# Routed experts: expert weights on the stationary side of gate and up, through a fixed buffer filled by VectorE

### What is the reference?

```python
logits = x @ gate_w
topk_ids = jnp.argmax(logits, axis=-1)
scores = jax.nn.sigmoid(jnp.max(logits, axis=-1))[:, None]
xs = x * scores
order = jnp.argsort(topk_ids)
g = _grouped_mm(xs[order], routed_gate_w, tokens_per_expert)
u = _grouped_mm(xs[order], routed_up_w, tokens_per_expert)
d = _grouped_mm(jax.nn.silu(g) * u, routed_down_w, tokens_per_expert)
routed_out = d[jnp.argsort(order)]
```

### Which lines change?

PE now multiplies with the weights stationary and x_t moving: four products of 128 columns each give gate and up already transposed, so that h is the stationary side of down as it stands. The weights come to PE from `w_cur`, a two-slot buffer that DVE fills by a copy of 128x512 from `w_gu`, with a register load of its own for each slot. The two transposes of h and ACT's copy of h_t are gone; the copy of x_t moves from DVE to ACT. PE's body works on the slots c + 2, c + 1 and c and loads one register, for down.

```diff
-        h_t = sb("h_t", [P, 2, MID0])
+        w_cur = sb("w_cur", [P, 2, 2 * MID0])
...
-            for c in (0, 1):
-                body(N8, c)
+            body(N8, 0)
...
-                for tile in (c - 2, c + 1):
-                    if slot_live(i, tile) and tile not in expert:
-                        expert[tile] = pe.value_load(slot_expert[0:1, ds(8 * i + tile, 1)], min_val=0,
-                                                        max_val=E0 - 1)
+                if slot_live(i, c) and c not in expert:
+                    expert[c] = pe.value_load(slot_expert[0:1, ds(8 * i + c, 1)], min_val=0, max_val=E0 - 1)
                 if slot_live(i, c + 2):
                     half, t = (c + 2) // 4 % 2, (c + 2) % 4
                     wait(pe, e_in[half], i, 16, 16 * ((c + 2) // 8 + 1), 16 * N8)
                     wait(pe, e_xt, i, 8, c + 1, SLOTS)
                     pe.transpose(ps[c % 2][:, 0:P], x_in[:, half, t, :], ident[:]).then_inc(e_t, 1)
-                if slot_live(i, c - 2):
-                    wait(pe, e_ht, i, 8, c - 1, SLOTS)
-                    wait(pe, e_y, i, 8, c - 3, SLOTS)
-                    for k in range(2):
-                        last = pe.matmul(ps[6 + c % 2][:, 0:P], h_t[:, c % 2, P * k:P * (k + 1)],
-                                         w_dn[:, ds(expert[c - 2], 1), k, :], start=(k == 0), stop=(k == 1))
-                    last.then_inc(e_dn, 1)
-                if slot_live(i, c - 1):
-                    wait(pe, e_h, i, 8, c, SLOTS)
-                    wait(pe, e_ht, i, 8, c - 2, SLOTS)
-                    for k in range(2):
-                        last = pe.transpose(ps[4 + (c - 1) % 2][:, P * k:P * (k + 1)],
-                                            h[:, (c - 1) % 2, P * k:P * (k + 1)], ident[:])
-                    last.then_inc(e_hps, 1)
                 if slot_live(i, c + 1):
                     wait(pe, e_h, i, 8, c, SLOTS)
+                    wait(pe, e_w, i, 8, c + 2, SLOTS)
                     wait(pe, e_xt, i, 8, c + 2, SLOTS)
-                    pe.matmul(ps[2 + (c + 1) % 2][:], x_t[:, (c + 1) % 2, :], w_gu[:, ds(expert[c + 1], 1), :],
-                              start=True, stop=True).then_inc(e_gu, 1)
+                    for m in range(4):
+                        last = pe.matmul(ps[2 + (c + 1) % 2][:, P * m:P * (m + 1)],
+                                         w_cur[:, (c + 1) % 2, P * m:P * (m + 1)], x_t[:, (c + 1) % 2, :],
+                                         start=True, stop=True)
+                    last.then_inc(e_gu, 1)
+                if slot_live(i, c):
+                    wait(pe, e_h, i, 8, c + 1, SLOTS)
+                    wait(pe, e_y, i, 8, c - 1, SLOTS)
+                    for k in range(2):
+                        last = pe.matmul(ps[6 + c % 2][:, 0:P], h[:, c % 2, P * k:P * (k + 1)],
+                                         w_dn[:, ds(expert[c], 1), k, :], start=(k == 0), stop=(k == 1))
+                    last.then_inc(e_dn, 1)
...
-                if slot_live(i, c - 1):
-                    wait(act, e_hps, i, 8, c, SLOTS)
-                    wait(act, e_dn, i, 8, c - 2, SLOTS)
-                    act.copy(h_t[:, (c - 1) % 2, :], ps[4 + (c - 1) % 2][:, 0:MID0]).then_inc(e_ht, 1)
+                if slot_live(i, c + 2):
+                    wait(act, e_t, i, 8, c + 3, SLOTS)
+                    wait(act, e_gu, i, 8, c + 1, SLOTS)
+                    act.copy(x_t[:, c % 2, :], ps[c % 2][:, 0:P]).then_inc(e_xt, 1)
...
+                if c >= 0 and slot_live(i, c):
+                    wait(dve, e_silu, i, 8, c + 1, SLOTS)
+                    wait(dve, e_dn, i, 8, c - 1, SLOTS)
+                    dve.tensor_tensor(h[:, c % 2, :], ps[2 + c % 2][:, MID0:2 * MID0], sg[:, c % 2, :],
+                                      ALU.mult).then_inc(e_h, 1)
+                if slot_live(i, c - 1):
+                    wait(dve, e_dn, i, 8, c, SLOTS)
+                    half = (c - 1) // 4 % 2
+                    if (c - 1) % 4 == 0:
+
+                        wait(dve, e_out[half], i, 16, 16 * ((c - 1) // 8), 16 * N8)
+                    dve.tensor_copy(y_go[:, half, (c - 1) % 4, :], ps[6 + (c - 1) % 2][:, 0:P]).then_inc(e_y, 1)
                 if slot_live(i, c + 2):
-                    wait(dve, e_t, i, 8, c + 3, SLOTS)
+                    expert = dve.value_load(slot_expert[0:1, ds(8 * i + c + 2, 1)], min_val=0, max_val=E0 - 1)
                     wait(dve, e_gu, i, 8, c + 1, SLOTS)
-                    dve.tensor_copy(x_t[:, c % 2, :], ps[c % 2][:, 0:P]).then_inc(e_xt, 1)
-                if slot_live(i, c - 2):
-                    wait(dve, e_dn, i, 8, c - 1, SLOTS)
-                    half = (c - 2) // 4 % 2
-                    if (c - 2) % 4 == 0:
-
-                        wait(dve, e_out[half], i, 16, 16 * ((c - 2) // 8), 16 * N8)
-                    dve.tensor_copy(y_go[:, half, (c - 2) % 4, :], ps[6 + c % 2][:, 0:P]).then_inc(e_y, 1)
-                if slot_live(i, c + 1):
-                    wait(dve, e_silu, i, 8, c + 2, SLOTS)
-                    wait(dve, e_hps, i, 8, c, SLOTS)
-                    dve.tensor_tensor(h[:, (c + 1) % 2, :], ps[2 + (c + 1) % 2][:, MID0:2 * MID0],
-                                      sg[:, (c + 1) % 2, :], ALU.mult).then_inc(e_h, 1)
+                    dve.tensor_copy(w_cur[:, c % 2, :], w_gu[:, ds(expert, 1), :]).then_inc(e_w, 1)
...
+            dve.wait_ge(s_slot, 8)
+            dve.wait_ge(s_wgu, 16 * 2 * NB)
```

More of the change, by code:

```diff
@@ L871, in layer0_experts @@
         e_t, e_xt, e_gu, e_silu, e_h = sem("e_t"), sem("e_xt"), sem("e_gu"), sem("e_silu"), sem("e_h")
-        e_hps, e_ht, e_dn, e_y = sem("e_hps"), sem("e_ht"), sem("e_dn"), sem("e_y")
+        e_w, e_dn, e_y = sem("e_w"), sem("e_dn"), sem("e_y")
         N8 = SLOTS // 8
```

### Where does the old version spend its time?

The page is one execution under the profiler, slowest core; times in us unless marked ns, Lnnn a source line. Parts: engine busy times, 40 slices in busy tenths (PEclk is TensorE's granted clock), DMA queues, the critical chain, the costliest instruction groups (busy, mean ns, idle before and its releaser), DMA issues. The chain is left out here.

```text
span 2095.3 us, 41239 instructions
## 1 busy us (share of the span) xinstructions
PE 1946.8 (93%) x12023; PEld 1370.6 (65%) x12025; DVE 1428.6 (68%) x3426; ACT 1099.6 (52%) x2016; POOL 548.4 (26%) x597
## 2 busy tenths in 40 slices
PE   5999999999999999964989877999999999999996
PEld 3566665656666665543855545888888888877885
DVE  6777788887788877648944434666666666666655
ACT  2656556665555566531333334555566555665562
POOL 2222222222222222203700003333333333333311
PEclk9999999999999999966999997999999999999998
DMA  2340000000000000202632220000000000000000
GB/s 68 97 112 21 20 20 20 20 19 16 20 20 20 20 20 18 83 0 82 206 90 66 64 76 27 11 13 13 11 10 10 10 10 10 10 10 10 10 5 11
DMA packets 86465, 72.22 MB, mean 34 GB/s; under 512 B 10128, under 2 KB 72720, under 8 KB 86160
## 3 DMA queue, kind: packets, MB, share of 16 engines
q1 hardware_dynamic: 82320, 63.20, 10.7%
q0 software_dynamic: 4096, 8.40, 1.3%
HBM read 33.81 MB, written 20.97 MB: 26 GB/s over the span
## 5 line engine op out<-in xcount | busy, mean ns | idle before, releaser
L467 ACT ACTIVATE probs<-ps_b 128x512 f32<-128x512 f32 (+1 forms) x704 | 382.8, 560 | 330.3 <-PE ps_b L283 324.1
L525 DVE TENSOR_REDUCE neg_max<-ps_a 128x1 f32<-128x512 f32 (+3 forms) x704 | 423.1, 637 | 72.7 <-PE ps_a L274 72.6
L283 PE MATMUL ps_b<-q_pk,k_z 128*128 128x512 f32 (+3 forms) x1024 | 340.7, 385 | 2.1 <-ACT probs L467 2.0
L659 POOL TENSOR_SCALAR_AFFINE_SELECT probs<-probs 128x512 f32<-128x512 f32 x256 | 163.4, 638 | 644.1 <-ACT probs L467 644.1
L271 PE MATMUL ps_a<-k_z,q_pk 128*128 128x512 f32 (+1 forms) x704 | 291.9, 416 | 9.3 <-DMA k_z<-k_pk 6.1
L299 PE MATMUL ps_o<-probs,v_pk 128*32 128x512 f32 (+3 forms) x2048 | 192.8, 449 | 0.0
L271 PEld LDWEIGHTS ps_a<-k_z,q_pk 128*128 128x128 f32 x704 | 134.5, 191 | 86.5 <-DVE neg_max L525 62.3
L283 PEld LDWEIGHTS ps_b<-q_pk,k_z 128*128 128x128 f32 x1024 | 180.6, 197 | 10.2 <-ACT probs L467 5.2
L274 PE MATMUL ps_a<-mask_b,ident_b 128*128 128x128 bf16 (+2 forms) x704 | 179.5, 255 | 0.0
L274 PEld LDWEIGHTS ps_a<-mask_b,ident_b 128*128 128x128 bf16 x704 | 67.7, 96 | 126.6 <-issue 111.7
L1432 PE MATMUL ps<-xn,phi_k 128*128 128x130 f32 x1024 | 118.5, 276 | 0.0
(11 more groups left out here) (285 smaller groups left out, 4235.0 us busy)
## 6 DMA issues: line engine op xcount, KB each, us to landing
k_z<-k_pk SPq DMA_DIRECT2D x256, 64.0 KB, 2.0
x_sorted<-zeros SPq DMA_DIRECT2D x12, 512.0 KB, 5.0
x_in<-x_sorted SPq DMA_DIRECT2D x24, 256.0 KB, 2.8
y_sorted<-y_go SPq DMA_DIRECT2D x24, 256.0 KB, 2.4
w_gu<-in_w_gate SPq DMA_DIRECT2D x16, 256.0 KB, 2.9
w_gu<-in_w_up SPq DMA_DIRECT2D x16, 256.0 KB, 3.2
w_dn<-in_w_down SPq DMA_DIRECT2D x16, 256.0 KB
out<-x_res SPq DMA_DIRECT2D x16, 256.0 KB, 2.3
```

The source lines that it names most:

```text
L283: last = pe.matmul(ps_b[score_bank(B_BANKS, g, u)][:, h * n:(h + 1) * n], k_z[:, g, h0 + h, kb * P:(kb + 1) * P], q_pk[:, g, 0:n], start=( ...
L467: act.activation(probs[:, s % 2, h0:h0 + heads, 0:n], ps_b[score_bank(B_BANKS, g, u)][:, 0:heads * n].rearrange("p (h c) -> p h c", h=head ...
L525: dve.tensor_reduce(neg_max[:, ga % 2, s, h0:h0 + heads], ps_a[score_bank(A_BANKS, ga, u)][:, 0:heads * n].rearrange("p (h c) -> p h c", h ...
L659: pool.affine_select(out=diag, in_=diag, compare_op=ALU.is_ge, fill=0.0, base=0, pattern=[[0, GH], [-1, P]], channel_multiplier=1).then_in ...
```

### How long did it take before?

| | |
|---|---|
| median of 3 runs | 2096.75 us (2094.87 to 2097.36) |
| span of the profiled execution | 2095.3 us |
| routed stage, 1058 to 1252 us | 194.0 us; PE busy 173.57, DVE 83.25, ACT 72.68, granted clock 0.99 |
| DVE copy of y, PSUM to SBUF, 128x128 (L1137) | 286 ns, 96 times |
| DVE copy of x_t, 128x128 (L1130) | 282 ns, 96 times |
| ACT copy of h_t, 128x256 (L1051) | 373 ns, 96 times |
| DVE product of 128x512 (L1628, another stage) | 692 ns |

### What did the forecast say?

PE's arithmetic and sequencer were taken to bind the routed stage nearly alike. At 1.90 us a slot plus 0.4 a turn, twelve turns save 2 us and the shorter pipeline 2: about 2093, predicted as 2092 us, range 2055 to 2113.

### Faster or slower?

New time over old: 0.9887, so faster.

The changed kernel takes 2072.88 us (median; 2071.15 to 2075.02) against 2096.86 us before, a ratio of 0.9887 with a 95% interval of 0.9875 to 0.9899: 24.0 us, or 1.1%, faster.

A forecast was written before the change was run, and what follows sets the result against it.

The forecast's parts named there:

- PE's arithmetic and its sequencer as the bounds: Routed stage: PE's arithmetic and its sequencer bind it nearly alike; a slot with one register load takes 1.63 us.
- a register load at 0.77 us: PE's sequencer: a second load lengthens the wait before the next weight load from 0.37 to 1.14 us, about 0.77 us.
- the three double loads of a turn: Old routed stage: 3 of 8 slots load twice, making a turn 15.77 us; the change removes the 3 extra loads.
- 1.46 us for a slot's 13 products: PE in a changed slot: arithmetic falls to 13 x 0.11 = 1.46 us, but only if the load is hidden.
- the shorter pipeline: Ends of the routed stage: the shorter pipeline saves 2 us, besides 2 us over twelve turns.
- the lower end: Routed stage: if PE's load were hidden, 12.1 us a turn would give 2053 us; the stated range starts at 2055.
- the time to issue a slot: PE's sequencer: 0.86 us for 9 products becomes 1.0 to 1.2 for 13; with the load, 1.8 to 2.0 a slot.
- The strongest way to the other side: DVE in the routed stage: load not hidden, slot 2.17 us, kernel 2115 us; slower overall had chance 0.34.
- the bound used: DVE's weight copy: at most 692 ns, within 1.40 us a slot beside h and y.

### Why was the prediction right about the direction and wrong about the size?

**The cause of the gain, and its place.** The kernel became 24.0 us faster (2096.86 to 2072.88 us), because TensorE's sequencer loads 8 registers a turn of the loop instead of 11. Two runs show it from both sides. The changed kernel with three loads a turn put back took 2095.44 us, a ratio of 0.9996 (0.9986 to 1.0006) to the kernel before: 22.6 of the 24.0 us were gone again. The old kernel with its products, transposes and copies untouched, but its expert numbers kept in registers over the turns (one load a slot), took 2066.84 us. Each load was also shorter in that run (0.56 us of the sequencer in place of 0.77), which by an estimate from its turn of the loop is worth up to 4 of its 29 us. So the recast itself, weights stationary and no transposes, added nothing to the speed as it stands: it is 6 us slower than the old flow of data with as many loads, of which up to 4 may be the shorter load.

**What the prediction had right.** It named PE's arithmetic and its sequencer as the bounds: in an old slot with one load the sequencer's own instructions fill 1.60 us and the products 1.63. It priced a register load at 0.77 us (0.77 to 0.80 in the trace) and counted the three double loads of a turn. It had 1.46 us for a slot's 13 products, though the working it gives, 13 x 0.11, makes 1.43; the short slots take 1.45 to 1.47 us. It gave 2 us to the shorter pipeline, and filling and draining it took 2.9 us less. It forecast faster, with a chance of 0.46 and a gain of 5 us, where 24 were measured. That its range of 2055 to 2113 us held the time is in good part luck: the lower end stood for a load that is wholly hidden, which is not what happened.

**The step that failed: the time to issue a slot.** It took the time left in an old slot, 0.86 us, as the sequencer's for issuing 9 products, raised it with the number of products to 1.0 to 1.2 us for 13, added the load, and used 1.90 us a slot, with 15.6 us a turn. That ate nearly the whole saving of the loads. Measured: 14.11 us a turn, 1.76 a slot. The 0.86 us were nearly right: between two loads of an old slot the trace has 0.82 us of the sequencer's own instructions, seven waits and register operations of about 0.12 us each. The scaling was wrong: a changed slot has six or seven of them, and they take 0.70 to 0.80 us where no wait holds them up, with four products more to issue. With PE's load moved ahead of the wait for h and VectorE's load left out (the choice of the expert for gate and up with it), slots with a load and 13 products took 1.45 to 1.49 us, so issue and load together fit in that.

**What held the slot at 1.76 us instead.** The saving of 0.18 us a slot in arithmetic was lost to a new wait. Before, two long products (512 columns, 0.86 us) were queued when the sequencer loaded its register. Now the load comes right after down, and down waits for h. In every second slot the next transpose starts 1.12 to 1.21 us after the end of h, with the engine idle before it, and the slot takes 1.92 to 2.00 us in place of 1.46. Moving PE's load ahead of that wait gave 2065.1 us and took the wait away. The chain then ran through VectorE's register load: leaving this load out too gave 2058.64 us. Of that run's 12.70 us a turn the products need 11.7; in the trace the branch of the loop adds 0.48 us to the sequencer and one load that is longer than the others adds 0.38. No run changed either, and why that load is longer stays open. In the old order with one shorter load a slot a turn took 13.20 us where the products need 13.08.

Work queued before a load ran on, and work behind it did not start. In the kernel before, a load of 0.77 us cost nothing while 0.86 us of products stood queued; in the changed kernel it was exposed when the wait for h had emptied the queue. "Advanced Engine Details and Errata" in the Trainium skill, section "Sequencer and Instruction Queues", says that other engine instructions can be read and queued while a control instruction executes. The trace differs for these loads: one held the sequencer from 1150.64 to 1151.39 us, and the transpose behind it, which doesn't use the loaded number, started at 1151.56 on an idle engine.

**The strongest way to the other side didn't come.** It feared that VectorE's own load isn't hidden and makes its slot 2.17 us. With that load alone left out (and the choice of the expert for gate and up with it) the changed kernel took 2076.69 us, with the same turn (14.13 us), so VectorE's load was not the bound. Its copy of the weights took 427 ns where the bound used was 692. "VectorE: DVE Perf Modes" in the Trainium skill, section "The perf-mode tier table", has a float32 copy within SBUF at twice the rate of a product of two tensors. The trace points the same way, with less than the full factor: 427 against 692 ns for 512 columns.

### What carries over to other kernels?

When a change cuts arithmetic and, on the side, the number of register loads or other work of the sequencer, try the second alone on the old kernel: here it brought all of the gain and more. Put a register load behind long queued work and ahead of a wait, not between a wait and the products that follow it: the move was worth 8 us here. And don't scale the time of issue with the number of products: here it went with the waits and register operations between them, which the trace lists as the sequencer's own.

### What did the runs show of the hardware?

- A register load from SBUF held TensorE's sequencer for 0.75 to 0.77 us, 0.30 of it the load proper and the rest register operations and a range check; a form without the check held it for 0.56. Slots with two loads took 2.36 us where those with one took 1.63, and 36 more loads cost the changed kernel 22.6 us, 0.63 us each.
- Four more products a slot added nothing to the sequencer's time: 0.82 us with 9 products and seven waits and register operations, about 0.71 with 13 products and six.
- The turn of the loop added 0.5 us where the sequencer had no time to spare (2.88 against 2.36 us in the kernel before, 1.19 against 0.71 us of the sequencer in the run without VectorE's load), and 0.1 us in a turn of 13.20 with the shorter loads of the old order.
- With PE's load moved, VectorE's weight copy started 0.9 to 1.36 us after the start of h, though only 0.70 us of work lay between them. Its register load took 0.31 us (median), some 0.5 to 0.7. A load of TensorE at the same time doesn't explain the long ones: in the changed kernel 15 loads of VectorE took over 0.4 us, and none of them overlapped one of TensorE.
